# Layer 2 of a four-layer block: the value and output matrices multiplied once, and the product applied to normalised x

## The chip, the core and the metric

The kernel runs on one core of one Trainium2 chip. The metric is device time in microseconds for one launch, median of several runs. A core has TensorE (PE in the rows; PEld is its weight load), VectorE (DVE), ScalarE (ACT), GpSimd (POOL) and SyncE (SP, which here only issues DMAs).

## What is computed

Four layers are applied in turn to x, 2048 tokens of 512 numbers. In each, x is normalised, and the outputs of an attention part and of a feed-forward part are added to it. Layer 2, which the change is about, is this in the reference (x has a batch of 1, so its attention sees sequences of length 1):

```python
xn = _layernorm(x, axis=-1)
x = x + _L2_attn_ref(xn, weight_qkv, weight_out) + _L2_ffn_ref(xn, Wr, router_bias, Wg, Wu, Wd, Sg, Su, Sd)

def _L2_attn_ref(x, weight_qkv, weight_out):
    l, n, e = x.shape
    q, k, v = jnp.split(jnp.einsum('lne,fe->lnf', x, weight_qkv), 3, axis=-1)
    ...
    attn = jax.nn.softmax(attn, axis=-1)
    out = jnp.einsum('nhlm,mnhd->lnhd', attn, v).reshape(l, n, e)
    return jnp.einsum('lne,fe->lnf', out, weight_out)

def _L2_ffn_ref(x, Wr, router_bias, Wg, Wu, Wd, Sg, Su, Sd):
    scores = jax.nn.softmax(flat @ Wr + router_bias, axis=-1)
    topk_scores, topk_idx = jax.lax.top_k(scores, K)
    ...
    hs = silu(einsum('nd,sdh->nsh', flat, Sg)) * einsum('nd,sdh->nsh', flat, Su)
    out = out + einsum('nsh,shd->nd', hs, Sd)
```

The left-out lines of `_L2_ffn_ref` are the routed experts: each token goes to 4 of 64, and an expert takes at most 128 tokens. `hs` is the shared experts' hidden layer. In `_L2_attn_ref` l is 1: with one key the softmax is 1, so the attention part of layer 2 is two matrix products, xn times the value matrix and that times the output matrix. Everything is float32.

## The kernel before

x stays in SBUF with features on the partitions: 4 chunks (C) of 128 features by 2048 tokens. Layer 2 runs over 4 blocks (NB) of 512 tokens (TB), each of 4 tiles (TPB) of 128 tokens. Its first part, `layer2_blocks`, does the normalisation, the routing, the attention part and the shared experts; a later part, `experts`, does the routed ones.

Every engine has its own program, in a fixed order, and they meet at semaphores. TensorE's results for a block are numbered groups (`Groups`), one PSUM bank each, in a ring of six banks (2 to 7). `wait_filled` waits until TensorE has filled a group, `wait_emptied` until ScalarE ("a") or VectorE ("v") has read it, `wait_free` until the group six before it has been read. Banks 0 and 1 belong to the normalisation and to the routing counts.

In a block TensorE does, in this order:

- the router logits: 16 matmuls of 64 columns (`wr`), group R;
- 16 transposes of xn, so that tokens stand on the partitions (ScalarE copies them to `rows`, from which GpSimd scatters them to the experts). These two together are called the opening of a block below;
- the values: 16 matmuls `wv` by xn, 512 columns each, groups V to V+3. ScalarE copies them to `value`, and does the routing's Exp (`route.scalar`) after the second copy;
- the shared experts' first half: for each j of 8, four matmuls `s_gate` and four `s_up`. ScalarE does Silu into `sg`, VectorE multiplies into `h`. After j = 1 come the routing counts (`route.tensor`, lines 1577 and 1578), which wait for `chosen`, VectorE's choice of the four experts (`route.choose`), which itself waits for the Exp;
- the mean of the next block (`tensor_mean`), when GpSimd has summed x over chunks (`pool_x`, done by GpSimd after the 16 scatters of a block);
- the output: four groups of 12 matmuls of 512 columns, 4 on `wo` and `value`, 8 on `s_down` and `h`. VectorE adds each to x. The next block's variance (`tensor_var`) stands before the second group.

A matmul of float32 stands in the profile as two records, so 16 matmuls are "x32" there. The normalisation of a block goes mean (TensorE), centring `xc` (VectorE), squares into the buffer of `xn` (ScalarE, L233), sums of them (GpSimd), variance (TensorE, L216), root `std` (ScalarE, L238), reciprocal and product (VectorE, L256 and L259).

Before block 0 SyncE issues the weights' loads, in two lots: `loaded_first` (`wr`, `br`, `wv`) and `loaded` (`s_gate`, `s_up`, `wo`, `s_down`). VectorE's first instruction in layer 2 waits for all of `loaded_first`, and so does TensorE ahead of block 0.

TensorE, ScalarE and VectorE run layer 2's blocks with `each_block` (a hardware loop over three blocks, then the last written out) and layer 3's with `each_pair` (a hardware loop over pairs of blocks, which with 4 blocks runs once, then the last pair written out).

Of the kernel before, what the change touches and what calls it, by code (L numbers as in the profile page):

```python
# [16 lines left out]
ACT = mybir.ActivationFunctionType  # L17
# [17 lines left out]
JS = 8  # L35
# [1622 lines left out]
def layer2_blocks(core, ctx, route, rows, sent):  # L1658
# [10 lines left out]
    norm = Norm(core, ctx, 2)  # L1669
    value = sb("value2", [P, C, TB])  # L1670
# [3 lines left out]
    grp = Groups(core, "v" + "a" * TPB + "a" * C + "av" * JS + "v" * C, ring=6)  # L1674
    R, ROWS, V = 0, 1, 1 + TPB
    PLACED_AFTER = 1
    FFN = V + C
    OUT = FFN + 2 * JS
    with nc.Block() as block:
        @block.sync  # L1680
        def _(sp):
            load(sp, core, [(wr[:, :, :], io["L2_wr"]), (br[:, :], io["L2_br"].partition_broadcast(P)),
                            (wv[:, :, :], io["L2_wv"])], first=True)
            load(sp, core, [(s_gate[:, :, :], io["L2_sg"]), (s_up[:, :, :], io["L2_su"]),
                            (wo[:, :, :], io["L2_wo"]), (s_down[:, :, :], io["L2_sd"])])

        @block.tensor
        def _(pe):
            pe.wait_ge(route.made.sem, 4)

            def body(b, more):
                grp.wait_block(pe, b)
                norm.wait_ready(pe, b)
                for t in range(TPB):
                    m = project(pe, k.ps[:, grp.bank(R), t * EXPERTS:(t + 1) * EXPERTS],
                                lambda c: norm.xn[:, c, t * P:(t + 1) * P], lambda c: wr[:, c, :])
                m.then_inc(k.filled.sem, 1)
                for t in range(TPB):
                    for c in range(C):
                        m = pe.transpose(k.ps[:, grp.bank(ROWS + t), c * P:(c + 1) * P],  # L1700
                                         norm.xn[:, c, t * P:(t + 1) * P], k.ident[:, :])
                    m.then_inc(k.filled.sem, 1)
                for oc in range(C):
                    grp.wait_free(pe, b, V + oc)
                    project(pe, k.ps[:, grp.bank(V + oc), :], lambda c: wv[:, c, oc * P:(oc + 1) * P],
                            lambda c: norm.xn[:, c, :]).then_inc(k.filled.sem, 1)
                pe.wait_ge(k.loaded.sem, k.loaded.base)
                for j in range(JS):
                    for u, w in enumerate((s_gate, s_up)):
                        g = FFN + 2 * j + u  # L1710
                        grp.wait_free(pe, b, g)
                        project(pe, k.ps[:, grp.bank(g), :], lambda c: w[:, c, j * P:(j + 1) * P],
                                lambda c: norm.xn[:, c, :]).then_inc(k.filled.sem, 1)
                    if j == PLACED_AFTER:
                        route.tensor(pe, b)
                if more:
                    pe.wait_ge(route.copied.sem, b + 1)
                    norm.tensor_mean(pe, b + 1)
                grp.wait_emptied(pe, b, OUT - 1)
                for oc in range(C):  # L1720
                    if more and oc == 1:
                        norm.tensor_var(pe, b + 1)
                    grp.wait_free(pe, b, OUT + oc)
                    for j in range(C + JS):
                        w, y = (wo, value) if j < C else (s_down, h)
                        c = j if j < C else j - C
                        m = pe.matmul(k.ps[:, grp.bank(OUT + oc), :], w[:, c, oc * P:(oc + 1) * P], y[:, c, :],
                                      start=j == 0, stop=j == C + JS - 1)
                    m.then_inc(k.filled.sem, 1)

            norm.tensor_mean(pe, 0)
            norm.tensor_var(pe, 0)
            pe.wait_ge(k.loaded_first.sem, k.loaded_first.base)
            each_block(pe, body)

        @block.scalar
        def _(act):
            def body(b, more):
# [4 lines left out]
                for oc in range(C):  # L1743
                    grp.wait_filled(act, b, V + oc)
                    act.activation(value[:, oc, :], k.ps[:, grp.bank(V + oc), :], ACT.Copy)\
                       .then_inc(k.emptied_a.sem, 1)
                    if oc == 1:
                        route.scalar(act, b)
                for j in range(JS):
# [4 lines left out]
                    act.activation(sg[:, j % 2, :], k.ps[:, grp.bank(g), :], ACT.Silu).then_inc(k.emptied_a.sem, 1)  # L1754
                if more:
                    norm.scalar(act, b + 1)

            norm.scalar(act, 0)
            each_block(act, body)

        @block.vector
        def _(dve):
# [3 lines left out]
            def body(b, more):  # L1766
# [15 lines left out]
                if more:  # L1782
                    norm.vector(dve, b + 1)
# [6 lines left out]
            each_block(dve, body)  # L1790

        @block.gpsimd
        def _(pool):
# [4 lines left out]
            for t in range(TT):  # L1798
# [8 lines left out]
                if t % TPB == TPB - 1 and t + 1 < TT:  # L1807
                    norm.pool_x(pool, (t + 1) // TPB)
                    norm.pool_squares(pool, (t + 1) // TPB)
# [466 lines left out]
def layout(inputs):  # L2276
# [21 lines left out]
    out["L2_wv"], out["L2_wo"] = chunked(a["L2_attn_weight_qkv"][2 * D:]), chunked(a["L2_attn_weight_out"])  # L2298
# [43 lines left out]
```

## Time and profile before

| | |
|---|---|
| median of 3 runs | 4394.33 us (4389.24 to 4395.66) |
| the profiled execution | 4398.62 us, of which the span of the profile is 4396.8 us |
| TensorE busy | 3981.4 us, 91% of the span |
| VectorE busy | 2066.8 us, 47% |
| ScalarE busy | 1321.2 us, 30% |
| GpSimd busy | 299.4 us, 7% |
| mean granted clock of TensorE | 0.942 of full speed |
| layer 2's blocks | from 1673 us (loads issued) to 2185 us (last matmul) |

Times in the rows count from the span's start. An engine's busy time overlaps the others', and 91% is a mean over stages with different limits. The granted clock is 1.00 where TensorE runs at 2.4 GHz and 0.50 where it runs at 1.2 GHz.

### The profile page before, as it was taken

The numbers are of one execution on the slowest core, as the hardware profiler recorded it, in microseconds if no ns is written. First come the engines' busy times: TensorE is split into PE (matmuls) and PEld (weight loads), VectorE is DVE, ScalarE is ACT, GpSimd is POOL, SyncE is SP. The second block draws the span as 40 slices with busy tenths as digits, with TensorE's granted clock in tenths as the row PEclk, the third lists the DMA queues.
The fourth block names the chain that finished last, engine by engine and source line by source line (L and its number), as shares of the span: only waits on it lengthen the run. The fifth ranks groups of instructions, "written<-read, shape, count | busy, mean of one in ns | idle before, by whom it ended". The sixth has DMA issues, their size and how long they took to land. (4 is left out here: it accounts for less than half of the span.)

```text
span 4396.8 us, 50673 instructions
## 1 busy us (share of the span) xinstructions
PE 3981.4 (91%) x19844; PEld 1667.9 (38%) x19844; DVE 2066.8 (47%) x3984; ACT 1321.2 (30%) x1895; POOL 299.4 (7%) x336
## 2 busy tenths in 40 slices
PE   7999998899987987999989279987899999999998
PEld 3444443344432323444467234432233333333333
DVE  6765501212216724222122455546666666677661
ACT  5556600111102541111022012211334444444442
POOL 1100000000000111122100511000000000000000
PEclk8999999999996967999999689997999999999999
DMA  6010101000003002000199632222111110001001
GB/s 249 12 54 20 33 10 74 38 15 14 15 0 55 20 8 90 25 21 15 51 334 343 188 117 81 67 87 55 46 40 45 35 30 26 21 17 25 21 4 39
DMA packets 130903, 268.10 MB, mean 61 GB/s; under 512 B 19508, under 2 KB 62132, under 8 KB 128272
## 3 DMA queue, kind: packets, MB, share of 16 engines
q1 hardware_dynamic: 107024, 216.16, 15.5%
q0 software_dynamic: 12288, 28.21, 2.2%
q10 hardware_dynamic: 11392, 20.98, 1.3%
q8 instruction: 137, 2.24, 0.2%
q14 instruction: 62, 0.51, 0.0%
HBM read 181.57 MB, written 89.06 MB: 62 GB/s over the span
## 5 line engine op out<-in xcount | busy, mean ns | idle before, releaser
L1128 DVE TENSOR_REDUCE part_max<-ps 128x1 f32<-128x512 f32 (+2 forms) x1600 | 898.0, 603 | 485.8 <-PE ps L1021 479.1
L1109 ACT ACTIVATE expT<-ps 128x1024 f32<-128x1024 f32 (+3 forms) x800 | 673.0, 893 | 974.6 <-PE ps L1056 820.9
L1021 PE MATMUL ps<-kst,qst 128*128 128x512 bf16 (+4 forms) x1600 | 483.4, 365 | 41.3 <-DVE part_max L1128 39.3
L1050 PE MATMUL ps<-qf,kf 32*128 32x512 f32 (+6 forms) x3200 | 425.6, 603 | 21.7 <-ACT expT L1109 9.8
L286 PE MATMUL ps<-xn,wf 128*128 128x512 f32 x832 | 361.2, 596 | 10.7 <-DVE wf L1468 10.7
L286 PE MATMUL ps<-xn_all,w_ring 128*128 128x512 f32 (+1 forms) x704 | 303.8, 594 | 2.8 <-PEq L496 2.8
L1070 PE MATMUL ps<-expT,ones 128*32 128x512 f32 (+3 forms) x2560 | 293.2, 530 | 0.0
L419 ACT ACTIVATE cand<-bit,table,step 128x256 f32<-128x256 int32 x528 | 265.9, 587 | 30.3 <-DVE bit L435 30.3
L286 PE MATMUL ps<-xn_all,wa 128*128 128x512 f32 x512 | 231.0, 613 | 30.4 <-DVE qg L598 19.1
L1021 PEld LDWEIGHTS ps<-kst,qst 128*128 128x128 bf16 (+1 forms) x1600 | 134.9, 99 | 302.4 <-DVE part_max L1128 232.0
L286 PEld LDWEIGHTS ps<-xn,wf 128*128 128x128 f32 x832 | 158.8, 191 | 209.6 <-issue 198.7
L1019 PE MATMUL ps<-mask_b,ident_b 128*128 128x128 bf16 x640 | 147.7, 234 | 74.4 <-DMA qst<-q_p 52.4
L1019 PEld LDWEIGHTS ps<-mask_b,ident_b 128*128 128x128 bf16 x640 | 61.2, 97 | 370.2 <-DVE part_max L1128 251.7
L286 PEld LDWEIGHTS ps<-xn_all,w_ring 128*128 128x128 f32 (+1 forms) x704 | 132.6, 189 | 174.0 <-issue 174.0
L1050 PEld LDWEIGHTS ps<-qf,kf 32*128 32x128 f32 (+1 forms) x3200 | 129.9, 190 | 130.9 <-issue 64.1
L453 DVE COPY_PREDICATED cand<-bits,cand 128x1024 f32<-128x1024 int32 (+2 forms) x198 | 166.6, 841 | 9.5
L286 PEld LDWEIGHTS ps<-xn_all,wa 128*128 128x128 f32 x512 | 100.6, 197 | 159.9 <-issue 137.6
L1474 DVE SCALAR_TENSOR_TENSOR h<-ps,s_hid,sg 128x512 f32<-128x512 f32 x44 | 33.0, 751 | 257.8 <-PE ps L286 257.8
L286 PE MATMUL ps<-h,wf 128*128 128x512 f32 x352 | 152.6, 593 | 1.2 <-issue 1.0
L1070 PE MATMUL ps<-expT,v_all 128*32 128x512 f32 (+3 forms) x1280 | 150.9, 543 | 0.0
L1070 PE MATMUL ps<-expT,v_one 128*32 128x512 f32 (+3 forms) x1280 | 150.0, 540 | 0.0
L1070 PEld LDWEIGHTS ps<-expT,ones 128*32 128x32 f32 x2560 | 82.7, 110 | 152.6 <-issue 147.1
(259 smaller groups left out, 4360.3 us busy)
## 6 DMA issues: line engine op xcount, KB each, us to landing
w_exp<-in_L_we SPq DMA_DIRECT2D x64, 768.0 KB, 5.3
slots_x<-zero SPq DMA_DIRECT2D x4, 4096.0 KB, 27.0
xe<-slots_x SPq DMA_DIRECT2D x64, 256.0 KB, 7.7
slots_y<-ye ACTq DMA_DIRECT2D x64, 256.0 KB, 6.5
qst<-q_p SPq DMA_DIRECT2D x128, 128.0 KB, 3.1
q_p<-halves SPq DMA_DIRECT2D x36, 256.0 KB, 2.8
idx<-in_L_idx SPq DMA_DIRECT2D x66, 128.0 KB, 2.0
wf<-in_L_wq SPq DMA_DIRECT2D x3, 2816.0 KB, 16.8
```

What stands on the lines that cost most here:

```text
L286: m = pe.matmul(out, weights(c), moving(c), start=c == 0, stop=c == chunks - 1)
L419: m = act.activation(self.cand[:, n % 2, q, :], self.bit0[:, n % 2, :], ACT.Identity, bias=self.table[:, 2 * q:2 * q + 1], scale=self.step ...
L453: dve.copy_predicated(self.cand[:, p, 0::stride, :], self.bits[:, p, q, :].unsqueeze(1).to_broadcast([P, n_out, PIECE]), self.cand[:, p, s ...
L1019: pe.matmul(k.ps[:, bank, width - P:width], k.ident_b[:, :], k.mask_b[:, :], start=True, stop=False, skip_group_check=True)
L1021: pe.matmul(k.ps[:, bank, 0:width], qst[0:K_M, b % 2, g, i * P:(i + 1) * P], kst[0:K_M, keys, 0 if quads[u].shared else g, c * TB:c * TB + ...
L1050: m = pe.matmul(k.ps[:, g, cols], kf[at:at + K_S, keys, j * P:(j + 1) * P], qf[at:at + K_S, slot, cols], start=not diagonal, stop=not whol ...
L1070: m = pe.matmul(k.ps[32 * g:32 * g + 32, 4 + n, cols], stationary, expT[:, s % 2, g, cols], start=j == 0, stop=j == TPB * (qb + 1) - 1, sk ...
L1109: act.activation(expT[:, s % 2, heads, span(s)], k.ps[:, heads, span(s)], ACT.Exp, scale=scale).then_inc(exp_done.sem, 1)
L1128: dve.tensor_reduce(part_max[:, b % 2, TPB * g + i, c:c + 1], k.ps[:, bank, 0:width], X_AXIS, ALU.max).then_inc(max_emptied.sem, 1)
L1474: dve.scalar_tensor_tensor(h[:, j, :], k.ps[:, grp.bank(g + 1), :], s_hid[:, 1, j:j + 1], sg[:, j % 2, :], ALU.mult, ALU.mult).then_inc(k. ...
```

## The change

The product of the output and the value matrix, `wvo`, is made once, ahead of block 0: 4 groups of 4 matmuls of 512 columns into banks 4 to 7, which ScalarE copies to SBUF. Each block then applies `wvo` to xn where it applied `wo` to `value`; the value groups and their copies are gone. As xn is now read until the end of a block, while the next one is being normalised, there are two xn buffers. The output matrix is loaded in the first lot. The routing's Exp comes after the first Silu. `each_pair`, which layer 3 uses as well, writes all four blocks out, without a hardware loop.

```diff
 def each_pair(eng, body):
-    with eng.Fori(0, NB // 2 - 1) as it:
-        for p in range(2):
-            body(2 * it + p, p, True)
-    for p in range(2):
-        body(NB - 2 + p, p, p == 0)
+    for b in range(NB):
+        body(b, b % 2, b < NB - 1)
...
-    norm = Norm(core, ctx, 2)
-    value = sb("value2", [P, C, TB])
+    wvo = sb("wvo2", [P, C, D])
+    norm = Norm(core, ctx, 2, buffers=2)
+    combined, joined = Tally(nc, ctx, "wvo_filled"), Tally(nc, ctx, "wvo_copied")
...
-    grp = Groups(core, "v" + "a" * TPB + "a" * C + "av" * JS + "v" * C, ring=6)
+    grp = Groups(core, "v" + "a" * TPB + "av" * JS + "v" * C, ring=6)
...
             load(sp, core, [(wr[:, :, :], io["L2_wr"]), (br[:, :], io["L2_br"].partition_broadcast(P)),
-                            (wv[:, :, :], io["L2_wv"])], first=True)
+                            (wv[:, :, :], io["L2_wv"]), (wo[:, :, :], io["L2_wo"])], first=True)
             load(sp, core, [(s_gate[:, :, :], io["L2_sg"]), (s_up[:, :, :], io["L2_su"]),
-                            (wo[:, :, :], io["L2_wo"]), (s_down[:, :, :], io["L2_sd"])])
+                            (s_down[:, :, :], io["L2_sd"])])
...
-                for oc in range(C):
-                    grp.wait_free(pe, b, V + oc)
-                    project(pe, k.ps[:, grp.bank(V + oc), :], lambda c: wv[:, c, oc * P:(oc + 1) * P],
-                            lambda c: norm.xn[:, c, :]).then_inc(k.filled.sem, 1)
...
                 grp.wait_emptied(pe, b, OUT - 1)
+                pe.wait_ge(joined.sem, C)
                 for oc in range(C):
                     if more and oc == 1:
-                        norm.tensor_var(pe, b + 1)
+                        norm.tensor_var(pe, b + 1, 1 - p)
                     grp.wait_free(pe, b, OUT + oc)
                     for j in range(C + JS):
-                        w, y = (wo, value) if j < C else (s_down, h)
+                        w, y = (wvo, xn) if j < C else (s_down, h)
...
             norm.tensor_mean(pe, 0)
-            norm.tensor_var(pe, 0)
             pe.wait_ge(k.loaded_first.sem, k.loaded_first.base)
-            each_block(pe, body)
+            for ic in range(C):
+                if ic == 2:
+                    norm.tensor_var(pe, 0)
+                project(pe, k.ps[:, 4 + ic, :], lambda c: wv[:, c, ic * P:(ic + 1) * P], lambda c: wo[:, c, :])\
+                    .then_inc(combined.sem, 1)
+            pe.wait_ge(joined.sem, C)
+            each_pair(pe, body)
...
-                for oc in range(C):
-                    grp.wait_filled(act, b, V + oc)
-                    act.activation(value[:, oc, :], k.ps[:, grp.bank(V + oc), :], ACT.Copy)\
-                       .then_inc(k.emptied_a.sem, 1)
-                    if oc == 1:
-                        route.scalar(act, b)
                 for j in range(JS):
...
                     act.activation(sg[:, j % 2, :], k.ps[:, grp.bank(g), :], ACT.Silu).then_inc(k.emptied_a.sem, 1)
+                    if j == 0:
+                        route.scalar(act, b)
...
-            norm.scalar(act, 0)
-            each_block(act, body)
+            norm.scalar_square(act, 0)
+            for ic in range(C):
+                act.wait_ge(combined.sem, ic + 1)
+                act.activation(wvo[:, ic, :], k.ps[:, 4 + ic, :], ACT.Copy).then_inc(joined.sem, 1)
+                if ic == 1:
+                    norm.scalar_root(act, 0)
+            each_pair(act, body)
```

VectorE and GpSimd change only in which xn buffer they take, and VectorE in `each_pair`. On the host, `L2_wv` is laid out untransposed, in the same size and shape.

Two places in the programs show what moves. The first is TensorE from the mean of block 0 to the shared experts of block 0. Before:

```order
L205 MATMUL ps<-xs,mean_w 128x512 [waits x_summed,route_made]
L216 MATMUL ps<-xn_2,mean_w 128x512 [waits sq_summed]
L269 UNCONDITIONAL_BRANCH [waits loaded_first]
L269 ISA
L182 REGISTER_ALU [waits emptied_v]
L286 MATMUL ps<-wr,xn_2 128x64 [waits xn_ready]
L286 MATMUL ps<-wr,xn_2 128x64 x15
L1700 MATMUL ps<-ident,xn_2 128x128 x16
L286 MATMUL ps<-xn_2,wv 128x512 x4
```

And of the changed kernel, at the same place:

```order
L205 MATMUL ps<-xs,mean_w 128x512 [waits x_summed,route_made]
L283 MATMUL ps<-wo,wv 128x512 [waits loaded_first]
L283 MATMUL ps<-wo,wv 128x512 x7
L216 MATMUL ps<-xn_2,mean_w 128x512 [waits sq_summed]
L283 MATMUL ps<-wo,wv 128x512 x8
L283 MATMUL ps<-wr,xn_2 128x64 [waits xn_ready,emptied_v,wvo_copied]
L283 MATMUL ps<-wr,xn_2 128x64 x15
L1699 MATMUL ps<-ident,xn_2 128x128 x16
L283 MATMUL ps<-xn_2,s_gate 128x512 [waits loaded]
```

Eight of the product's 16 matmuls stand between the mean and the variance of block 0, and eight after the variance; the values' matmuls are gone, and the transposes are followed by `s_gate`.

The second is ScalarE, in a block from the copies of the transposes to the second Silu. Before:

```order
L1741 ACTIVATE rows<-ps 128x512
L95 REGISTER_ALU
L1745 ACTIVATE value<-ps 128x512 [waits filled]
L95 REGISTER_ALU
L1745 ACTIVATE value<-ps 128x512 [waits filled]
L1570 REGISTER_ALU
L1571 ACT_TABLE_LOAD
L1571 ACTIVATE expd<-logits 128x256 [waits route_shifted]
L95 REGISTER_ALU
L1745 ACTIVATE value<-ps 128x512 [waits filled]
```

And of the changed kernel, from the root of block 0:

```order
L238 ACT_TABLE_LOAD
L238 ACTIVATE std<-ps,eps 128x512 [waits ln_var]
L1758 ACTIVATE wvo<-ps 128x512 [waits wvo_filled] x2
L1742 ACTIVATE rows<-ps 128x512 [waits filled] x4
L1749 ACT_TABLE_LOAD
L1749 ACTIVATE sg<-ps 128x512 [waits filled]
L1568 ACT_TABLE_LOAD
L1568 ACTIVATE expd<-logits 128x256 [waits route_shifted]
L1749 ACT_TABLE_LOAD
L1749 ACTIVATE sg<-ps 128x512 [waits filled]
```

The Exp (`expd`) stood behind two value copies and now stands behind the first Silu, with one more load of a function table in each block; ahead of block 0 the root's table load stands behind the first two copies of `wvo`.

## Rows read from the trace of the kernel before

**Rows 1.** The page: its span, and TensorE's busy time, share and instructions.

```profile
span 4396.8 us, 50673 instructions
PE 3981.4 (91%) x19844; PEld 1667.9 (38%) x19844; DVE 2066.8 (47%) x3984; ACT 1321.2 (30%) x1895; POOL 299.4 (7%) x336
```

**Rows 2.** Busy time by stretch of layer 2: window, length, engines, granted clock, DMA.

```profile
1698.10:1722.20 24.10, 24.05 (x80) 16.44 (x81) 5.37 (x32) 5.88 (x9) 0.00 (x0) 0.78 0.00 1
1722.20:1822.30 100.10, 99.17 (x233) 43.81 (x231) 27.99 (x76) 10.54 (x13) 22.97 (x20) 1.00 0.11 40
1822.30:1844.40 22.10, 22.06 (x80) 14.38 (x81) 5.11 (x31) 5.88 (x9) 0.00 (x0) 0.85 0.00 0
...
1944.80:1966.60 21.80, 21.74 (x79) 14.10 (x80) 4.81 (x30) 5.88 (x9) 0.00 (x0) 0.84 0.00 0
...
2067.30:2086.40 19.10, 19.09 (x80) 11.46 (x81) 5.37 (x33) 5.56 (x9) 0.00 (x0) 1.00 0.00 1
2086.40:2184.70 98.30, 97.44 (x229) 43.05 (x227) 19.33 (x72) 6.66 (x10) 15.59 (x16) 1.00 0.04 14
```

**Rows 3.** Waits of TensorE, 1700 to 2190 us: total, times, longest.

```profile
PE ps L286 <- DVE x L1787: 2.8, 3, 1.0
```

**Rows 4.** Timeline of TensorE, block 3: start, length, what, idle time before.

```profile
2067.31 3.79 PE L286 MATMUL ps<-wr,xn 128*128 128x64 f32 x32 [0.89 <-DVE x L1787]
2070.93 1.92 PE L1700 MATMUL ps<-ident,xn 128*128 128x128 f32 x16
2072.68 13.90 PE L286 MATMUL ps<-xn,wv 128*128 128x512 f32 x32
2086.42 3.60 PE L286 MATMUL ps<-xn,s_gate 128*128 128x512 f32 x8
```

**Rows 5.** Timeline ahead of block 0, the chain of its normalisation.

```profile
1681.54 2.29 DVE L249 TENSOR_TENSOR xc<-x,ps 128x2048 f32<-128x2048 f32 x1
...
1689.58 2.08 PE L216 MATMUL ps<-xn,mean_w 128*128 128x512 f32 x2 [9.86 <-POOL xn L199]
1691.69 0.69 ACT L238 ACTIVATE std<-ps,eps 128x512 f32<-128x512 f32 x1 [4.62 <-PE ps L216]
1692.41 3.35 DVE L256 RECIPROCAL rstd<-std 128x512 f32<-128x512 f32 x1 [8.59 <-ACT std L238]
```

**Rows 6.** Issues of two loads by SyncE, then their size and median time to landing.

```profile
1673.98 0.42 SPq L299 DMA_DIRECT2D wv<-in_L_wv  x1
1674.44 0.43 SPq L299 DMA_DIRECT2D s_gate<-in_L_sg  x1
...
s_gate<-in_L_sg SPq DMA_DIRECT2D x1, 2048.0 KB, 11.6
...
wv<-in_L_wv SPq DMA_DIRECT2D x1, 1024.0 KB, 7.2
```

**Rows 7.** Stretches in which 512-column matmuls begin after idle time, columns as before.

```profile
1655.40:1660.40 5.00, 5.00 (x6) 2.14 (x7) 1.50 (x2) 0.00 (x0) 0.00 (x0) 0.50 0.00 0
...
772.80:776.30 3.50, 3.50 (x4) 1.48 (x5) 0.00 (x0) 0.00 (x0) 0.00 (x0) 0.50 0.92 386
```

**Rows 8.** Timelines in block 0: the Exp, the choice, the counts, GpSimd's last sum.

```profile
1715.57 0.60 ACT L1745 ACTIVATE value<-ps 128x512 f32<-128x512 f32 x1 [2.84 <-PE ps L286]
1716.18 1.28 ACT L1571 ACT_TABLE_LOAD   x1
1717.48 0.42 ACT L1571 ACTIVATE expd<-logits 128x256 f32<-128x256 f32 x1
...
1725.87 0.60 ACT L1754 ACTIVATE sg<-ps 128x512 f32<-128x512 f32 x1 [1.53 <-PE ps L286]
...
1722.99 0.18 DVE L1618 CAST best_f<-best_e 128x32 f32<-128x32 uint32 x1
...
1735.97 0.59 PE L1577 MATMUL ps<-picked_e,earlier 128*128 128x256 f32 x2
...
1773.99 1.27 POOL L191 TENSOR_TENSOR xs<-xs 128x512 f32<-128x512 f32 x1
```

More of the change, by code:

```diff
@@ L1668, in layer2_blocks @@
     s_gate, s_up, s_down = sb("s_gate", [P, C, HS]), sb("s_up", [P, C, HS]), sb("s_down2", [P, JS, D])
-    norm = Norm(core, ctx, 2)
-    value = sb("value2", [P, C, TB])
+    wvo = sb("wvo2", [P, C, D])
+    norm = Norm(core, ctx, 2, buffers=2)
+    combined, joined = Tally(nc, ctx, "wvo_filled"), Tally(nc, ctx, "wvo_copied")
     h, sg = sb("h2", [P, JS, TB]), sb("sg2", [P, 2, TB])
-    grp = Groups(core, "v" + "a" * TPB + "a" * C + "av" * JS + "v" * C, ring=6)
-    R, ROWS, V = 0, 1, 1 + TPB
+    grp = Groups(core, "v" + "a" * TPB + "av" * JS + "v" * C, ring=6)
+    R, ROWS = 0, 1
     PLACED_AFTER = 1
-    FFN = V + C
+    FFN = 1 + TPB
     OUT = FFN + 2 * JS
@@ L1689, in _, with body @@
             pe.wait_ge(route.made.sem, 4)
-            def body(b, more):
+            def body(b, p, more):
+                xn = norm.xn_of(b, p)
                 grp.wait_block(pe, b)
@@ L1695, in body @@
                     m = project(pe, k.ps[:, grp.bank(R), t * EXPERTS:(t + 1) * EXPERTS],
-                                lambda c: norm.xn[:, c, t * P:(t + 1) * P], lambda c: wr[:, c, :])
+                                lambda c: xn[:, c, t * P:(t + 1) * P], lambda c: wr[:, c, :])
                 m.then_inc(k.filled.sem, 1)
@@ L1712, in body @@
                         project(pe, k.ps[:, grp.bank(g), :], lambda c: w[:, c, j * P:(j + 1) * P],
-                                lambda c: norm.xn[:, c, :]).then_inc(k.filled.sem, 1)
+                                lambda c: xn[:, c, :]).then_inc(k.filled.sem, 1)
                     if j == PLACED_AFTER:
@@ L1731, in _, with body @@
             norm.tensor_mean(pe, 0)
-            norm.tensor_var(pe, 0)
             pe.wait_ge(k.loaded_first.sem, k.loaded_first.base)
-            each_block(pe, body)
+            for ic in range(C):
[5 more added lines that the diff above has]
+            each_pair(pe, body)
         @block.scalar
         def _(act):
-            def body(b, more):
+            def body(b, p, more):
                 for t in range(TPB):
@@ L1764, in _, with body @@
             route.prepare(dve)
-            def body(b, more):
+            def body(b, p, more):
                 grp.wait_filled(dve, b, R)
@@ L1782, in body @@
                 if more:
-                    norm.vector(dve, b + 1)
+                    norm.vector(dve, b + 1, p=1 - p)
                 for oc in range(C):
@@ L1789, in _ @@
             norm.vector(dve, 0)
-            each_block(dve, body)
+            each_pair(dve, body)
         @block.gpsimd
@@ L1808, in _ @@
                     norm.pool_x(pool, (t + 1) // TPB)
-                    norm.pool_squares(pool, (t + 1) // TPB)
+                    norm.pool_squares(pool, (t + 1) // TPB, (t + 1) // TPB % 2)
             pool.wait_ge(sent.sem, 16 * TT * TOPK)
@@ L2297, in layout @@
     out["L2_wr"], out["L2_br"] = chunked(a["L2_ffn_Wr"].T), a["L2_ffn_router_bias"]
-    out["L2_wv"], out["L2_wo"] = chunked(a["L2_attn_weight_qkv"][2 * D:]), chunked(a["L2_attn_weight_out"])
+    out["L2_wv"] = np.ascontiguousarray(a["L2_attn_weight_qkv"][2 * D:].reshape(C, P, D).transpose(1, 0, 2))
+    out["L2_wo"] = chunked(a["L2_attn_weight_out"])
     for n, name in (("L2_sg", "L2_ffn_Sg"), ("L2_su", "L2_ffn_Su")):
```

4 lines of the change are left out of this document (2 added, 2 removed).

## The prediction, made before the changed kernel had run

> **What bounds the kernel now.** I read the page first, for the engines' shares. TensorE is busy 91% of the 4396.8 us span, no other engine over 47% [rows 1]. That is a mean over many stages, so the second view is the busy time by stretch of layer 2, the only layer whose arithmetic changes. In six of its eight stretches, shown there, TensorE is busy to within 1.0 us: 24.05 of 24.10 us, 99.17 of 100.10, 22.06 of 22.10, 97.44 of 98.30 [rows 2]. VectorE and ScalarE each have less than a third of those times to do. Third, the waits of TensorE from block 0 on: the one named is for VectorE's last addition to x at the start of blocks 1 to 3, 2.8 us over three times [rows 3]. So inside the blocks TensorE's own work sets the time, and matmuls removed there come off the end, if nothing that they covered comes out. Fourth, the timeline of the stretch ahead of block 0 [rows 5]: there TensorE does two matmuls and otherwise waits, while the first normalisation goes round four engines.
>
> A block's opening (logits and transposes) differs in length from block to block. The stretch of opening and values takes 24.1, 22.1, 21.8 and 19.1 us in blocks 0 to 3 [rows 2]. The values take 13.74 us of it (2072.68 to 2086.42, rows 4), which leaves 10.36, 8.36, 8.06 and 5.36 us for the openings. What differs is the granted clock: 0.78, 0.85 and 0.84 in the first three stretches, 1.00 in the last [rows 2], so part of the first three openings ran at 1.2 GHz and all of the fourth at 2.4.
>
> **The change, part by part.**
>
> *Values removed.* 16 matmuls in each of 4 blocks, 13.74 us a block at full clock, back to back [rows 4]: 4 x 13.74 = 55.0 us off. I take the full-clock price for all four, as what was slow is in the openings' figures above. The 16 copies of `value` on ScalarE lay beside this work and are worth nothing by themselves.
>
> *The product of the matrices.* 16 matmuls of the same size: 13.74 us at full clock, ahead of block 0, where TensorE idles. What it costs is how much later block 0 opens. Two things push.
>
> First the load. VectorE's centring and TensorE's product wait for the whole first lot, which now ends with `wo`. `wv` landed at 1673.98 + 7.2 = 1681.2, the load behind it, 2 MB, at 1674.44 + 11.6 = 1686.0 [rows 6]: 4.8 us for 2 MB, so `wo`, 1 MB, lands 2.4 us after `wv`, at 1683.6. The centring goes from 1681.54 [rows 5] to 1683.9, and the squares' sums are ready for TensorE at 1689.58 + 2.4 = 1692.0 in place of 1689.58.
>
> Second the queues. The variance now stands behind eight product matmuls on TensorE, 6.87 us at full clock from about 1683.7. They start at half clock after idling. In two other places where such matmuls start so, the clock was 0.50 for the first 3.5 and for the first 5.0 us [rows 7]; that costs 1.75 to 2.5 us more, so the eight end at 1692.3 to 1693.1, 0.3 to 1.1 us after the sums are ready. On ScalarE the root's table load now stands behind the copy of the second product group: 0.2 us to start the copy, 0.60 for it, 1.28 for the load (durations as in rows 8), so the root starts at 1694.4 to 1695.2 (the variance is there by then). From the root's start at 1691.69 [rows 5] to block 0's opening at 1698.1 [rows 2] it was 6.4 us; so xn is ready at 1700.8 to 1701.6. The other eight matmuls follow the variance, end at 1700.1 to 1700.9, and their last copy 0.8 us later, at 1700.9 to 1701.7. The two paths end together, and block 0 opens at 1700.9 to 1701.7: 2.8 to 3.6 us later than now. I take 3.2.
>
> Here a rule of the Trainium skill can be weighed. The row shows the value copy ending at 1716.17 and the Exp starting at 1717.48, 1.31 us with the table load between them [rows 8]. The Trainium skill's page "ScalarE: Activation LUTs", section "What ACT_TABLE_LOAD costs", adds to a load of about 1283 ns a drain of about 1380 ns, 2.66 us for each switch. By the page the root would start 1.4 us later and the sum below would be 53.5 us in place of 54.9; the row shows the load alone, and I go by the row.
>
> *The openings.* Block 0's opening now follows 15 us of dense matmuls and some 0.8 us of waiting, which is how blocks 1 to 3 open now [rows 3], so its 10.36 us go. Of those three openings two were partly at half clock (8.36 and 8.06, mean 8.21) and one not (5.36), for no cause that the rows separate. I carry two in three over to four openings: 4 x 5.36 + 2.67 x 2.85 = 29.0 us, against 32.1 now, 3.1 us off. Bounds: none at half clock 21.4 (10.7 off), all four 32.8 (0.7 more).
>
> *The Exp behind the first Silu.* Nothing on the path, if the choice is made before the counts. The shared experts of block 0 begin at 1722.2 and the first Silu, that waits for their first group, at 1725.87, 3.65 us on. In the changed kernel the Exp follows at 3.65 + 0.60 + 1.31 = 5.56. From the Exp's start to the end of `best_f`, which marks the choice, it is 1723.17 - 1717.48 = 5.69, so the choice is there at 11.25. TensorE comes to the counts at 1735.97 - 1722.2 = 13.77 [rows 8]. The cover is 2.5 us; now it is 12.8. Everything after the counts (slots, scatters, GpSimd's sums for the next mean, which end at 1775.3, rows 8) keeps its distance from them, and TensorE comes to that mean 16 groups of 3.43 us and 0.9 us of counts after 1722.2, at 1778.0. After the Exp (to 5.98) the table for Silu is loaded again, to 7.26, and the second Silu's group is full only at 3.65 + 6.87 = 10.52.
>
> *Two xn buffers, blocks written out, another layout on the host.* Nothing: the second buffer lets xn be read during the next squares, which `value` allowed before. TensorE's gaps at the loop's turns are no longer than at its exit: 2.8 us over three with the longest 1.0 [rows 3], 0.89 at the exit [rows 4]. Bounds: nothing, to 0.2 us off. Layer 3's loop ran once, so its blocks run as before.
>
> Sum: -55.0 + 3.2 - 3.1 = -54.9 us. The profiled execution took 4398.62 us, 4.3 more than the median of the three runs (4394.33); the changed one should come to 4343.7 profiled, and 4339.4 as a median.
>
> **The rivals.**
>
> *No opening at half clock.* For it: the fourth was not [rows 4]. Against: two of three were. The sum becomes -55.0 + 2.8 - 10.7 = -62.9, 4331.4. The Trainium skill's page "TensorE: Matmul & The Clock Gate", section "Why this matters for your kernels", puts a fall in mid-kernel down to idle gaps longer than the ones here; by it this case would hold. The trace disagrees in two blocks. Chance 0.08.
>
> *The product runs at half clock to its end.* Then eight matmuls take 13.7 us, to 1697.4, the variance 1.7, the other eight 13.7, to 1712.9, the copy 0.8: block 0 opens at 1713.7, 15.6 us late, with its opening slow as now. -55.0 + 15.6 = -39.4, 4354.9. For it: in block 0's first stretch the clock averages 0.78 although TensorE is busy from its start [rows 2], so being busy does not raise it at once; against it, the 512-column matmuls of rows 7 were slow for 5.0 us at most. Chance 0.07.
>
> *The choice comes late and the counts wait.* ScalarE would have to take over 2.5 us more than worked out above. If the Exp came a whole pair of groups later, 6.87 us, the counts would wait 4.4 us in each block, 17.5 in all: -37.4, 4356.9. Against it: each of its steps has a row. Chance 0.03.
>
> *Slower: the written-out blocks starve for instructions.* Two more bodies of layer 2 must be brought in as new code, where a loop ran them again. It undoes the gain at 27 us for each of the two, and makes the kernel slower by over 0.2% at 32 us each. Against it: block 3 is written out and run once in the present kernel, and its last stretch has 97.44 of 98.30 us busy [rows 2], with no stall of that kind. At 35 us each the time would be 4409. Chance 0.03.
>
> **How the numbers follow.** The forecast (product hidden but for 3.2 us, some openings slow) has 0.79. Its own bounds are -55.0 + 3.6 + 0.7 = -50.7 and -62.9; the launches of the present kernel lie 6.4 us apart, 3 either way, and stretches at half clock in layers 2 and 3 may fall otherwise when everything is 55 us earlier. I give 4331 to 4349: it leaves out the half-clock product, the late choice, the slower case and the tails of the forecast, near 0.2. Within 0.2% (8.8 us), about what a measurement of this kernel can tell from no change, there is only a part of the starving case, 0.01; slower 0.03; faster 0.96.
>
> **What the changed profile would show.** No `value` copies; shared experts right after the transposes. `wo` lands near 1683.6. Product matmuls start near 1683.7, slow for 3.5 to 5 us; the root starts at 1694.4 to 1695.2; block 0 opens at 1700.9 to 1701.7. Blocks 1 to 3 open 105.5 to 109 us after the one before. TensorE's waits from block 0 on are still only those for x; a wait of the counts (`picked_e`) for the choice would show the cover of 2.5 us wrong. Layer 3's stretches keep their lengths to a few us. I would be wrong most by a block 0 that opens after 1705, or by a stretch in experts or layer 3 that takes the gain back.

## The result, and the profile after

The changed kernel is faster, and by more than the range allowed. Its median is 4327.94 us (4325.4 to 4333.69), that of the kernel before, run beside it, 4392.45 us: 64.5 us less. The ratio of the launches is put at 0.9858, with a 95% interval of 0.9844 to 0.9872, which is 56 to 69 us off (the two medians alone give 0.9853). The forecast was 4339.4 us (54.9 off), with a range that began at 4331. In the table of experiments below, the ratio of b_written_out leaves out one launch of twelve, which took 4858.95 us in a slow state at a mean clock of 0.816; its median counts it.

The page of the changed kernel, its span and its busy times, answers to [rows 1]:

```profile
span 4327.0 us, 50049 instructions
PE 3925.2 (91%) x19748; PEld 1640.2 (38%) x19748; DVE 2066.0 (48%) x3984; ACT 1318.1 (30%) x1887; POOL 299.8 (7%) x336
```

TensorE has 96 records less, which are 128 of the values less 32 of the product. The span is 69.8 us shorter than in the old profile, 5 us more than the medians differ by. To see what belongs to the change, I measure one stretch in all profiles: "layer 2's stretch", from SyncE's issue of the first weight (`wr`) to its issue of the first expert's weights (`w_exp`). SyncE in the changed kernel:

```profile
1666.85 0.36 SPq L296 DMA_DIRECT2D wr<-in_L_wr  x1
...
1668.20 0.43 SPq L296 DMA_DIRECT2D wo<-in_L_wo  x1
...
2115.65 0.36 SPq L1856 DMA_DIRECT2D w_exp<-in_L_we  x1
```

And in the kernel before:

```profile
1673.09 0.36 SPq L299 DMA_DIRECT2D wr<-in_L_wr  x1
...
2186.20 0.36 SPq L1854 DMA_DIRECT2D w_exp<-in_L_we  x1
```

513.1 us before, 448.8 after: 64.3 us less in layer 2. The changed kernel also came to layer 2 6.2 us earlier, with nothing changed ahead of it, and took 0.8 us more after it (the rest of the 69.8). The 6.2 us are in layer 1's attention, where TensorE's clock was low for longer in the old profile. The same 20.5 us of it, first before, then after (columns as in rows 2):

```profile
1370.30:1390.80 20.50, 20.46 (x97) 5.74 (x94) 13.14 (x25) 6.15 (x9) 4.09 (x8) 0.51 0.15 34
```

```profile
1369.70:1390.20 20.50, 19.66 (x128) 6.62 (x129) 16.38 (x33) 7.85 (x11) 4.09 (x8) 0.83 0.14 34
```

At 0.51 of full clock TensorE got through 97 records there, at 0.83 through 128. A second profile of the kernel before (below) comes to layer 2 at 1666.7 us, so this is chance between executions and no effect of the change.

Layer 2's stretch by time, changed kernel; it answers to [rows 2]. First the opening of block 0, its rest, the openings of blocks 1 to 3, and the rest of block 3; the last two rows are earlier and are the product's:

```profile
1694.60:1700.00 5.40, 5.37 (x49) 5.39 (x50) 1.37 (x4) 1.13 (x3) 0.00 (x0) 1.00 0.01 3
1700.00:1799.90 99.90, 99.12 (x234) 43.79 (x232) 31.85 (x104) 13.86 (x17) 22.98 (x20) 1.00 0.11 40
1799.90:1805.30 5.40, 5.40 (x49) 5.40 (x50) 1.37 (x4) 1.13 (x3) 0.00 (x0) 1.00 0.00 0
1905.20:1910.60 5.40, 5.40 (x49) 5.40 (x50) 1.37 (x4) 1.13 (x3) 0.00 (x0) 1.00 0.00 0
2010.50:2015.90 5.40, 5.40 (x49) 5.40 (x50) 1.37 (x4) 1.13 (x3) 0.00 (x0) 1.00 0.02 3
2015.90:2114.20 98.30, 97.41 (x230) 43.03 (x228) 23.22 (x101) 9.97 (x14) 15.59 (x16) 1.00 0.04 14
1677.20:1680.30 3.10, 3.09 (x4) 1.51 (x5) 2.53 (x5) 0.47 (x1) 0.00 (x0) 0.50 1.00 428
1680.30:1694.00 13.70, 13.57 (x31) 5.55 (x29) 5.16 (x2) 5.29 (x7) 3.60 (x2) 0.98 0.71 302
```

The column to read is the granted clock: 0.50 for the product's first 3.1 us, 0.98 in the rest of it, and 1.00 in all four openings, which take 5.4 us each. Before, they took 10.3, 8.3, 7.9 and 5.4. TensorE's timeline of blocks 0 to 2 in the old profile, the logits, the values and the first matmuls of `s_gate`:

```profile
1698.15 7.09 PE L286 MATMUL ps<-wr,xn 128*128 128x64 f32 x32 [6.49 <-DVE xn L259]
...
1708.44 13.96 PE L286 MATMUL ps<-xn,wv 128*128 128x512 f32 x32
1722.23 3.60 PE L286 MATMUL ps<-xn,s_gate 128*128 128x512 f32 x8
...
1822.34 5.05 PE L286 MATMUL ps<-wr,xn 128*128 128x64 f32 x32 [0.97 <-DVE x L1787]
...
1830.60 14.32 PE L286 MATMUL ps<-xn,wv 128*128 128x512 f32 x32
1844.75 3.60 PE L286 MATMUL ps<-xn,s_gate 128*128 128x512 f32 x8
...
1944.86 4.72 PE L286 MATMUL ps<-wr,xn 128*128 128x64 f32 x32 [0.97 <-DVE x L1787]
...
1952.78 14.66 PE L286 MATMUL ps<-xn,wv 128*128 128x512 f32 x32
1967.28 3.60 PE L286 MATMUL ps<-xn,s_gate 128*128 128x512 f32 x8
```

An opening goes from its first line to the values, and the values from there to `s_gate`.

The start-up, changed kernel, answers to [rows 5]:

```profile
1677.21 8.94 PE L283 MATMUL ps<-wo,wv 128*128 128x512 f32 x16 [3.73 <-DMA wo<-in_L_wo]
...
1685.98 1.02 PE L216 MATMUL ps<-xn,mean_w 128*128 128x512 f32 x2
1686.18 0.60 ACT L1758 ACTIVATE wvo<-ps 128x512 f32<-128x512 f32 x1 [2.84 <-PE ps L283]
1686.79 1.28 ACT L238 ACT_TABLE_LOAD   x1
1686.84 7.03 PE L283 MATMUL ps<-wo,wv 128*128 128x512 f32 x16
1688.09 0.69 ACT L238 ACTIVATE std<-ps,eps 128x512 f32<-128x512 f32 x1
...
1694.63 3.76 PE L283 MATMUL ps<-wr,xn 128*128 128x64 f32 x32 [0.77 <-ACT wvo L1758]
```

Block 0 opens 27.8 us after the first load's issue (1694.63 - 1666.85), before 25.1 (1698.15 - 1673.09; the first figure is block 0's first matmul): 2.7 us later. The last copy of `wvo` ends at 1694.50 and xn is ready at 1694.49, so the two paths end together; the profile names the copy for the wait of 0.77 us. In the second profile of the changed kernel (after_again, below) block 0 opens 28.3 us after the first load's issue, 3.2 us later than before. There the product's first half took longer, 9.4 us against 8.8:

```profile
1678.47 9.53 PE L283 MATMUL ps<-wo,wv 128*128 128x512 f32 x16 [3.62 <-DMA wo<-in_L_wo]
1687.84 1.02 PE L216 MATMUL ps<-xn,mean_w 128*128 128x512 f32 x2
```

The waits of TensorE in 1666 to 2120 us, changed kernel, answer to [rows 3]:

```profile
PE ps L205 <- POOL earlier L1563: 5.6, 1, 5.6
...
PE ps L283 <- DMA wo<-in_L_wo: 3.7, 1, 3.7
PE ps L283 <- DVE x L1789: 2.3, 3, 0.8
...
PE ps L1723 <- DVE h L1780: 0.9, 1, 0.9
PE ps L283 <- ACT wvo L1758: 0.8, 1, 0.8
```

The first stands ahead of the mean of block 0, and the one for `h` is in the old profile too, at 0.9 us. There is no wait at the counts. Their cover is read from VectorE's last step of the choice and the counts' first matmul in block 0, which answer to [rows 8]:

```profile
1711.05 0.18 DVE L1615 CAST best_f<-best_e 128x32 f32<-128x32 uint32 x1
...
1713.72 0.59 PE L1574 MATMUL ps<-picked_e,earlier 128*128 128x256 f32 x2
```

The choice is there at 1711.23, 2.5 us ahead.

**Where 64.3 us came from**, out of the two profiles: the openings 31.8 to 21.5 us, 10.3 off. The values 56.2 off, and not 4 x 13.74 = 55.0, since in blocks 1 and 2 the half clock lasted into them (14.15 and 14.50 us). The gaps ahead of openings 1 to 3 went from 2.8 to 2.3, 0.5 off. The start-up is 2.7 on. The sum is -64.3.

### The profile page after: what moved, and what is told of

The parts are those of the page before. It is cut to its first block and busy times, and to the rows that moved or that the text cites. A ratio compares the mean times of both kernels' runs of the same rounds, so it can differ in the third digit from the quotient of the medians.

```text
span 4327.0 us, 50049 instructions
## 1 busy us (share of the span) xinstructions
PE 3925.2 (91%) x19748; PEld 1640.2 (38%) x19748; DVE 2066.0 (48%) x3984; ACT 1318.1 (30%) x1887; POOL 299.8 (7%) x336
## 5 line engine op out<-in xcount | busy, mean ns | idle before, releaser
L283 PE MATMUL ps<-xn,wf 128*128 128x512 f32 x832 | 361.1, 596 | 10.7 <-DVE wf L1465 10.7
```

The costliest lines, as they stand in the source:

```text
L283: m = pe.matmul(out, weights(c), moving(c), start=c == 0, stop=c == chunks - 1)
```

## The experiments

The open question was the openings: what in the changed program makes them fast? The theories are named in the expectations: "gap" (the fall to half clock comes from the length of TensorE's wait ahead of an opening), "turn" (it comes from the hardware loop), "chance" (from nothing in the program), and later "moment" (an opening is slow or fast by when it begins, as it stands to the clock's earlier changes). Beside these I tested the other terms of the sum: product, cover, values. The measures are the time against the kernel before on the same chip, and from the profile the openings 1 to 3 and layer 2's stretch:

| kernel | median us | ratio to before (95%) | gap us | openings 1, 2, 3 us | layer 2's stretch us |
|---|---|---|---|---|---|
| before | 4392.45 | | 0.97, 0.97, 0.89 | 8.3, 7.9, 5.4 | 513.1 |
| before_again | 4394.55 (one run) | | the same | 8.2, 7.9, 5.4 | 513.2 |
| b_written_out | 4387.99 | 0.9986 (0.9975 to 0.9997) | 0.78 | 7.9, 5.4, 5.4 | 509.2 |
| b_no_values | 4335.83 | 0.9877 (0.9859 to 0.9895) | 0.97, 0.97, 0.89 | 8.1, 5.4, 5.4 | 454.4 |
| b_gap_long | 4395.44 | 1.0008 (0.9999 to 1.0017) | 1.57, 1.57, 1.49 | 8.7, 8.6, 8.6 | 518.1 |
| b_more_dense | 4389.00 | 0.9992 (0.9983 to 1.0001) | 0.97, 0.97, 0.89 | 5.4, 5.4, 5.4 | 510.0 |
| changed | 4327.94 | 0.9858 (0.9844 to 0.9872) | 0.78 | 5.4, 5.4, 5.4 | 448.8 |
| after_again | 4324.23 (one run) | | 0.78 | 5.4, 5.4, 5.4 | 449.3 |
| a_pair_loop | 4328.72 | 0.9859 (0.9842 to 0.9877) | 0.78 | 5.4, 5.4, 5.4 | 449.5 |
| a_gap_short | 4326.30 | 0.9844 (0.9830 to 0.9857) | 0.91 | 5.4, 5.4, 5.4 | 449.8 |
| a_gap_long | 4327.53 | 0.9852 (0.9837 to 0.9868) | 1.38 | 5.4, 5.4, 5.4 | 451.6 |
| a_more_dense | 4336.04 | 0.9872 (0.9857 to 0.9887) | 0.78 | 7.0, 5.4, 8.0 | 460.4 |
| a_no_product | 4334.81 | 0.9857 (0.9841 to 0.9874) | 0.78 | 5.4, 5.4, 7.9 | 455.6 |
| a_exp_later | 4352.03 | 0.9906 (0.9890 to 0.9922) | 0.78 | 5.4, 5.4, 5.4 | 477.2 |

The median of the kernel before moves by some 2 us from one series of launches to the next, and single launches lie up to 20 us apart, so differences of a few us among the kernels are read from the stretch of one profile each (two for before and for the changed kernel). The whole-launch times can't resolve them: the ratio of a_no_product, for one, is that of the changed kernel.

**before_again** is the kernel before, unchanged.

> The kernel before, unchanged, for another profile of it. Theory 'turn': TensorE falls to half clock in the openings of blocks 1 and 2 (8.4 and 8.1 us in place of 5.4), which stand behind a turn of the hardware loop and a gap of 0.97 us, and not in block 3, behind the loop's exit and 0.89 us. Theory 'chance': which openings are slow differs from one execution to the next, so another pattern than slow, slow, fast may show. Both expect a span of 4385 to 4400 us; layer 1's attention had 14 us more at half clock in the old profile of before than in that of the changed kernel, and if that is chance too, it will differ here from 4397 by about as much.

The openings came out slow, slow, fast once more, to within 0.1 us of the first profile, and the stretch at 513.2 us. The part ahead of layer 2 was 6.4 us shorter. So chance moved what lies before, and the pattern in layer 2 stayed.

**b_written_out.**

```diff
-            each_block(pe, body)
+            for b in range(NB):
+                body(b, b < NB - 1)
```

(and so for ScalarE and VectorE, in layer 2 alone)

> Before, with layer 2's blocks written out and nothing else changed (values, one xn buffer, load order as before). Theory 'turn': the gaps at the openings shrink from 0.97 to about 0.8 us and all of the openings 1 to 3 run at full clock, so 5.5 to 6.5 us are gained. Theory 'chance': some of the three are still slow, and the gain is under 1 us (the gaps alone).

3.9 us less in the stretch, one opening slow in place of two. An opening behind no loop, with a gap of 0.78 us, can be slow, so "turn" does not hold as it stood. Nor does "gap" explain these three: the same gap, the same work and no loop, and the first is slow where the second and third are not. TensorE's timeline, the logits of the three:

```profile
1822.62 4.71 PE L286 MATMUL ps<-wr,xn 128*128 128x64 f32 x32 [0.78 <-DVE x L1789]
...
1944.96 3.79 PE L286 MATMUL ps<-wr,xn 128*128 128x64 f32 x32 [0.78 <-DVE x L1789]
...
2063.99 3.79 PE L286 MATMUL ps<-wr,xn 128*128 128x64 f32 x32 [0.78 <-DVE x L1789]
```

**b_no_values** leaves the values out and computes no attention part in layer 2.

```diff
-                for oc in range(C):
-                    grp.wait_free(pe, b, V + oc)
-                    project(pe, k.ps[:, grp.bank(V + oc), :], lambda c: wv[:, c, oc * P:(oc + 1) * P],
-                            lambda c: norm.xn[:, c, :]).then_inc(k.filled.sem, 1)
...
-                        w, y = (wo, value) if j < C else (s_down, h)
+                        w, y = (wo, wv) if j < C else (s_down, h)
...
+                    if j == 0:
+                        route.scalar(act, b)
```

> Before, with the value matmuls and their copies left out; the output's four matmuls read a weight tile in place of the values, so the attention part of layer 2 is not computed. The loop stays, the product is not there, the Exp follows the first Silu. Theory 'turn': openings 1 and 2 stay slow, block 0's too, and 55 us are gained: 4337 to 4338. Theory 'chance': the same median within 3 us, but the slow openings may be others. By both the counts do not wait for the choice.

58.7 us off the stretch: the matmuls' 55, and block 2's opening, no longer slow although its gap is still 0.97 us. So the values' removal with the Exp moved, in the loop and with one xn buffer, gives most of the gain. The rest, 5.6 us to the changed kernel, is block 0's opening (10.3 to 5.4), one more fast opening and shorter gaps, less what the product costs.

**a_pair_loop** puts the old form of `each_pair` back.

```diff
-    for b in range(NB):
-        body(b, b % 2, b < NB - 1)
+    with eng.Fori(0, NB // 2 - 1) as it:
+        for p in range(2):
+            body(2 * it + p, p, True)
+    for p in range(2):
+        body(NB - 2 + p, p, p == 0)
```

> The changed kernel with the old form of the pairs: a hardware loop that runs once, then the last pair. No turn is ever taken back, but waits use registers. Theory 'turn' in its form 'a longer gap': gaps at the openings of 0.9 to 1.0 us inside the loop's part, one or two slow openings, 3 to 6 us slower than the changed kernel. In its form 'a branch taken back': as the changed kernel, within 1 us. Theory 'chance': as the changed kernel, within 2 us, with some slow openings in the profile.

The stretch is 0.7 us longer than in the first profile of the changed kernel and 0.2 longer than in the second; the 0.7 is all ahead of block 0, which opens 28.5 us after the first load's issue. Writing the pairs out gave nothing by itself.

**a_gap_short and a_gap_long** lengthen the wait ahead of an opening and nothing else.

```diff
                     xs = k.x[:, oc, bass.ds(b * TB, TB)]
+                    if oc == C - 1:
+                        dve.tensor_copy(pause[:, 0:64], k.ps[:, grp.bank(OUT + oc), 0:64])
```

(in a_gap_long `dve.tensor_tensor(pause[:, :], k.ps[:, grp.bank(OUT + oc), :], xs, ALU.add)`)

> The changed kernel with one VectorE copy of 64 columns (about 0.2 us) ahead of the last addition to x in each block; what it writes isn't used. So the gap at the openings of blocks 1 to 3 grows from 0.78 us to about 1.0, the length at which 5 of 6 openings were slow in the kernels with a loop. Theory 'gap': two or three of the three openings are slow again (8 us in place of 5.4), and the kernel is 5 to 9 us slower than the changed one. Theory 'turn' (it is the loop itself, its branch or the code brought in again): all stay at 5.4, and it is slower by 0.6 us, three gaps' 0.2.

> The same with an addition of 512 columns (about 0.7 us) in the copy's place: gaps of about 1.5 us. Theory 'gap': all three openings slow, 8 to 10 us slower than the changed kernel (2.1 for the gaps, 2.5 to 2.9 for each opening). Theory 'turn': openings at 5.4, 2.1 us slower.

"Gap" failed as a cause that is enough by itself. At 0.91 us (0.13 more, where 0.2 was expected) and at 1.38 us all six openings ran at full clock. Opening 1 of a_gap_long:

```profile
1800.40 3.79 PE L283 MATMUL ps<-wr,xn 128*128 128x64 f32 x32 [1.38 <-DVE x L1792]
1804.02 1.92 PE L1700 MATMUL ps<-ident,xn 128*128 128x128 f32 x16
```

The longer gaps cost what they are: of the 2.8 us in the stretch with a_gap_long, 1.8 are 3 x 0.6, 0.6 is the same addition at the end of the last block, and 0.4 lies ahead of block 0.

**a_no_product** leaves the product out; the output matrix stands in its place, so the attention part is not the reference's.

```diff
-            for ic in range(C):
-                if ic == 2:
-                    norm.tensor_var(pe, 0)
-                project(pe, k.ps[:, 4 + ic, :], lambda c: wv[:, c, ic * P:(ic + 1) * P], lambda c: wo[:, c, :])\
-                    .then_inc(combined.sem, 1)
-            pe.wait_ge(joined.sem, C)
...
-                        w, y = (wvo, xn) if j < C else (s_down, h)
+                        w, y = (wo, xn) if j < C else (s_down, h)
```

> The changed kernel without the product: the output matrix is used as it is in the product's place, so the attention part of layer 2 is not computed as it should be. The loads stay as they are. If the product costs what the forecast said, block 0 opens 27.5 us after the first load is issued less the 0.8 to 1.0 us by which the queues held it up, at about 27. But TensorE then comes to block 0 without dense work ahead, its opening takes 10.3 us again in place of 5.4, and the kernel is 4 us slower than with the product. The rival, that the product's 15.8 us are paid for somewhere, expects it faster by some us.

Leaving 13.7 us of matmuls out made the stretch 6.8 us longer. Block 0 opens 27.2 us after the first load's issue, 0.6 earlier than with the product (1.1 earlier than in after_again), which is what the queues cost; the other 2.1 us of the start-up are the load's. But it opens at half clock; TensorE's timeline there:

```profile
1698.38 7.06 PE L283 MATMUL ps<-wr,xn 128*128 128x64 f32 x32 [6.58 <-DVE xn L259]
1705.23 2.76 PE L1699 MATMUL ps<-ident,xn 128*128 128x128 f32 x16
```

The opening takes 9.4 us in place of 5.4. Opening 3 is slow too, which costs 2.5 us in it and 0.8 in the matmuls behind it, and which the 4 us expected did not hold. So of the 6.8 us, 4.1 less 0.6 follow from the product's place ahead of block 0, and 3.3 are a slow opening that another distance might not have had. The product and its load delay block 0 by 2.7 us and spare it 4.1, so the product pays for itself by what TensorE's clock is when block 0 begins.

**a_exp_later.**

```diff
-                    if j == 0:
+                    if j == 1:
                         route.scalar(act, b)
```

> The changed kernel with the Exp behind the second Silu instead of the first, 6.87 us later. If the cover of the choice is 2.5 us as worked out, TensorE waits about 4.4 us for it at the counts of each block, 17.5 us in all, 4345 to 4346, and perhaps more where the gap brings half clock. If the counts had more cover than that, less.

The cover is as worked out. TensorE's waits from 1700 to 2130 us:

```profile
PE ps L1574 <- DVE best_f L1615: 17.1, 4, 4.3
PE ps L283 <- DVE x L1789: 2.3, 3, 0.8
```

The stretch grew by 28.4 us though, 11.3 more than the waits. 0.7 of it lies ahead of block 0; the rest came with TensorE at half clock behind each of the four waits. The first of them:

```profile
1715.43 0.77 PE L1574 MATMUL ps<-picked_e,earlier 128*128 128x256 f32 x2 [4.26 <-DVE best_f L1615]
1716.00 1.06 PE L1575 MATMUL ps<-before,ones_p 128*128 128x256 f32 x2
1716.85 4.84 PE L283 MATMUL ps<-xn,s_gate 128*128 128x512 f32 x8
```

The eight records of `s_gate` take 3.60 us at full clock.

**The last four runs.** With "gap" and "turn" failed, and the pattern of before the same in two profiles, the theory left was the moment at which an opening begins, as it stands to the clock's own changes. By it the clock's rise in block 0 fixes that moment for what follows: from the opening of block 0 to that of block 1 it is 124.2 and 124.3 us in the two profiles of before. If so, moving an opening a little, by whatever means, turns slow into fast or fast into slow.

```diff
                         route.tensor(pe, b)
+                        for n in (TB, 3 * P):
+                            pe.matmul(k.ps[:, 1, 0:n], k.mean_w[:, :], xn[:, 0, 0:n], start=True, stop=True)
```

This is a_more_dense; b_more_dense adds one matmul of 512 columns to the kernel before, at the same place; b_gap_long adds a_gap_long's instruction to the kernel before; after_again is the changed kernel.

> The changed kernel with two more matmuls in each block behind the routing counts (512 and 384 columns, 1.5 us at full clock, into the variance's bank, not used). The gaps at the openings stay 0.78 us and there is no loop. Theories 'gap' and 'turn': openings 1 to 3 stay at 5.4, layer 2 takes 448.7 + 4 x 1.5 = 454.7 us. Theory 'moment': the openings move by 1.5 us a block, into the moments that were slow in the other kernels; two or three of the three take 8 us, and layer 2 takes 460 to 463 us.

> The changed kernel, unchanged, for another profile. Theory 'moment' expects the same pattern, all four openings fast, because the clock's rise in the product matmuls stands at the same distance from them; layer 2 takes 448 to 450 us. If the pattern were left to chance, one or two of the three later openings would be slow. What lies before layer 2 may differ by up to 10 us.

> The kernel before, loop and all, with VectorE doing an addition of 512 columns (about 0.7 us, its result isn't used) ahead of the last addition to x in each block. The gaps at openings 1 to 3 grow by about 0.6 us, to 1.5. Theory 'gap': openings 1 and 2 stay slow and the third becomes slow, 4 to 5 us more. Theory 'turn': slow, slow, fast as before, 1.8 us more. Theory 'moment' (an opening is slow or fast by the moment at which it begins, as the clock's earlier changes stand to it, and a delay moves it): openings 1 and 2 are moved by 0.6 and 1.2 us, out of the moments that were slow; all three run at 5.4 us, and layer 2 from its first load to the experts' first load takes 509 to 510 us in place of 513.1: more waiting, less time.

> The kernel before with one more matmul of 512 columns (0.86 us) in each block behind the routing counts, into the variance's bank, not used. Loop, turns and the gaps of 0.97 us stay. Theories 'gap' and 'turn': openings 1 and 2 slow as before, layer 2 takes 513.1 + 4 x 0.86 = 516.5 us. Theory 'moment': openings 1 to 3 begin about 0.9, 1.4 and 1.9 us later as counted from the moments that were slow, all run at 5.4 us, and layer 2 takes about 510 us: more work, less time. If openings stay slow, the moment alone doesn't decide it where the gap is near 1 us.

a_more_dense: two of three openings slow, with gaps of 0.78 us and no loop, as "moment" expected. The stretch is 460.4 us, of which 6 us are the added matmuls. TensorE's logits:

```profile
1806.87 4.60 PE L283 MATMUL ps<-wr,xn 128*128 128x64 f32 x32 [0.78 <-DVE x L1791]
...
2022.11 4.79 PE L283 MATMUL ps<-wr,xn 128*128 128x64 f32 x32 [0.78 <-DVE x L1791]
```

after_again: the pattern of the changed kernel again, although the product ran slow for longer than in the first profile.

b_more_dense: 3.4 us of matmuls more, and the stretch 3.1 us shorter, 510.0 us, the number expected. The ratio, 0.9992 with an interval up to 1.0001, does not resolve so little. Openings 1 and 2, behind the loop's turns:

```profile
1819.34 3.78 PE L286 MATMUL ps<-wr,xn 128*128 128x64 f32 x32 [0.97 <-DVE x L1788]
...
1939.42 3.78 PE L286 MATMUL ps<-wr,xn 128*128 128x64 f32 x32 [0.97 <-DVE x L1788]
```

b_gap_long missed: all three slow, where "moment" expected none, 518.1 us. Opening 1 came 124.6 us after opening 0, 0.4 later than in before, with a gap of 1.57 us. In a_gap_long gaps of 1.38 us did no harm at other moments. So neither the gap nor the loop decides alone. The moment fits before and after, each twice, and the two runs with added matmuls; the miss would fit too if a longer gap made more moments slow. That last is a guess: no run here holds the moment and changes the gap alone, so how the two combine stays open.

## Why the prediction was wrong, point by point

- **The bound** was right: in layer 2's blocks TensorE is busy but for the gaps, before and after. That TensorE waits "only" for x left out the wait of 0.9 us for `h`, which is in both profiles and changes nothing.
- **Values removed**, 55.0 us: 56.2 measured. I had taken the full-clock price for all four, "as what was slow is in the openings' figures". It was not all there: two of my windows in [rows 2] end ahead of the values, at 1844.40 where they end at 1844.75, and at 1966.60 where they end at 1967.28. So 1.2 us of half clock in the values of blocks 1 and 2 were in part missed, and a slow opening was worth up to 3.3 us with what it left to the values, not 2.85.
- **Product**, +3.2 (2.8 to 3.6): +2.7, and +3.2 in the second profile. `wo` landed 2.5 us after `wv` (1668.20 + 9.0 against 1667.74 + 7.0), where 2.4 was worked out. Eight matmuls took 8.8 us, 1.9 more than at full clock, where the rows allowed 1.75 to 2.5. The copy and xn were ready together, as forecast. From the copy's end to the root, with the table load between them, it was 1.31 us (1686.78 to 1688.09). The Trainium skill's page "ScalarE: Activation LUTs", section "What ACT_TABLE_LOAD costs", would have 2.66 here, with a drain behind the load; the trace disagrees, as it did before.
- **Openings**, -3.1 (0.7 more to 10.7 off): -10.3. This is the step that failed. I carried "two in three" over to the new kernel, because two of three openings had been slow for no cause that I saw, and so I treated a fixed pattern as a rate. Two profiles of before and two of the changed kernel show the same pattern each. What the runs showed in its place is two things. Block 0's opening, behind the product, fell from 10.3 to 5.4 us, and is 9.4 without the product. Openings 1 to 3 were all fast, which the experiments tie to when they begin, with b_gap_long as the case that does not fit. The change had moved the clock's rise ahead of block 0 and made the blocks 105.3 us long in place of 122 to 124, so nothing of the old pattern had a claim to stay. I had the right value among the bounds (10.7 off), as the rival "no opening at half clock", 4331.4 us, at 0.08. With the values' 1.2 us and the gaps' 0.5 that rival comes to 64.6 off, where the stretch lost 64.3.
- **That rival's reason.** The Trainium skill's page "TensorE: Matmul & The Clock Gate", section "Why this matters for your kernels", puts falls down to idle gaps longer than those here. The openings of the changed kernel are as that rule has it; but in the 14 profiles 12 of 42 openings of blocks 1 to 3 were slow behind gaps of 0.78 to 1.57 us. The trace disagrees with the rule as the reason.
- **The Exp's cover**, 2.5 us: 2.5 measured (1711.23 to 1713.72), and a_exp_later waited 4.3 us a block where 4.4 was forecast. The price of that rival, 17.5 us, was too small: 27.7 from block 0 on, with the half clock behind each wait.
- **Buffers, writing out**: nothing to 0.2; the gaps shrank from 2.8 to 2.3 us in all. a_pair_loop, with gaps of 0.78 us too, shows that this is not the pairs' form. In b_written_out, of 3.9 us, 0.5 are the gaps, and most of the rest is one slow opening less, which the bound of 0.2 had not in it. No block starved for instructions: the last has TensorE busy for 97.41 of 98.30 us.
- **The range**, 4331 to 4349, had the bound -62.9 at its edge, with the launches' scatter on top. It should have begun some 4 us lower: I gave all of the lower side to the rival's 0.08.

## What to carry to other kernels

Multiplying two constant matrices once is worth the matmuls that it removes, at the price of their stretch; and its own matmuls can cost little where TensorE waits anyway, or less than nothing where they bring it to the first block at full clock. If some stretches of a periodic kernel run at half clock, find out whether the pattern repeats from profile to profile before you carry it over as a rate. If it repeats, a change of a block's length can change it, to either side, and the range has to hold "all" and "none" with real weight.

## What the runs showed of the hardware

- Adding work made a stretch shorter: 0.86 us of matmuls in each of four blocks took 3.1 us off 513.1 (b_more_dense, one profile). Removing 13.7 us of matmuls made one longer by 6.8 us (a_no_product, one profile), of which 4.1 are the opening of block 0.
- TensorE was busy with the logits and transposes of block 0's opening for 10.3 us in the old kernel and stayed at half clock throughout (7.09 us for the logits, 3.79 at full clock).
- A slow opening costs 1.6 to 3.3 us. Of 42, 12 were slow, the same ones in both profiles of before and none in both of the changed kernel, at gaps of 0.78 us (3 kernels) as well as 1.57 us. In one kernel, with equal gaps and work and no loop, one was slow and two were not (b_written_out), so the gap alone does not decide it.
- A wait of 4.3 us amid dense matmuls cost some 2.6 us more than itself (a_exp_later: 27.7 us from block 0 on, for 17.1 us of waits, four times).
- Ahead of layer 2 the same instructions took up to 10 us more or less from profile to profile (layer 2's first load at 1663 to 1674 us). In the two profiles compared above, the difference lies with TensorE's clock in layer 1's attention.
